# Layer 1's token list with exchanged matmul operands; low parts, normals and unit vectors on Pool; batch 0's turn one mixing tick behind its rows

### What does this kernel compute?

```python
x = L0_attn_x
xn = _layernorm(x)
x = x + linear_attention(xn) + _L0_ffn_ref(xn)      # 4 heads of 32; 8 experts, top 2, hidden 256
xn = _layernorm(x)
x = x + softmax_attention(xn) + _L1_ffn_ref(xn)     # 16 heads of 64, ALiBi, causal, 2 null keys, l2-normed q and k;
return x                                            # 8 experts in 4 groups, 2 groups, top 2, inter 256
```

### Which lines change?

1. Layer 1's list: lanes and numbers change places in the 32 matmuls, so that the sum is 40x128. DVE copies it to SBUF, PE turns it (one transpose), and DVE converts it one step later than before. The loads of the tiles' rows and the tiles start one step later (`TILE0`).
2. On POOL instead of DVE: the low parts of layer 1's up weights (four of 128x1024), the normals of batches 4 to 7, and the unit vectors of batch 3.
3. At the start of layer 1, mixing ticks 7 to 12 go from steps -15 to -10 to steps -13 to -8, and batch 0's normals from step -16, ahead of tick 6 on DVE, to step -15, behind it.  PE turns batch 0's normals at step -13, ahead of that step's tick; so one mixing tick, in place of three, stands between.

```diff
-        b_source = [b_prT[:, 64:64 + SLOTS], b_gate[:, 256:256 + SLOTS]]
+        b_source = [b_prT[:, 64:64 + SLOTS], b_gate[:, 256 + P:256 + P + SLOTS]]
+        b_lanes = b_gate[0:SLOTS, 256:256 + P]
-        TILE0 = 3 * STEPS - 1
+        TILE0 = 3 * STEPS
-        ON_DVE = (0, 3)
+        ON_DVE = (0,)
-        MIX_AHEAD, MIX_STEP = 6, -STEPS
+        MIX_AHEAD = 6
+        MIX_AT = [-STEPS, -13, -12, -11, -10, -9, -8]
# POOL
+            def x1_normal(b):
+                pool.wait_ge(x1_r, 4)
+                pool.wait_ge(xn_set, b)
+                for i in range(T * b, T * b + T):
+                    ins = nc.gpsimd.tensor_scalar(xf_all[:, i], acc_all[:, i], rowmv[:, i, 0:1], rowr[:, 0, i:i + 1], ALU.subtract, ALU.mult)
+                ins.then_inc(xn_set, 1)
+            def split_up(c):
+                pool.wait_ge(up_hi[1], c + 1)
+                nc.gpsimd.tensor_tensor(quarter(up_l, c), raw_up(1, c), quarter(up_h, c).bitcast(F32), ALU.subtract).then_inc(up_lo[1], 1)
 ...
+                if 22 <= s < 26:
+                    x1_normal(s - 18)
+                if s - 1 in SPLIT_AT:
+                    split_up(SPLIT_AT.index(s - 1))
-                if s == SOURCE0 + 7:
+                if s == SOURCE0 + 8:
# every engine that mixes
-                if MIX_STEP <= s < MIX_STEP + B + 5 - MIX_AHEAD:
-                    mixing(MIX_AHEAD + s - MIX_STEP)
+                if s in MIX_AT:
+                    mixing(MIX_AHEAD + MIX_AT.index(s))
# DVE
                 if s == -STEPS:
                     x1(0)
                     x1_variances(0)
+                if s == 1 - STEPS:
+                    x1_normal(0)
                     x1_rhos(0)
-                    x1_normal(0)
-                if 22 <= s < 26:
-                    x1_normal(s - 18)
                 if s == SOURCE0 + 6:
                     slots(1)
+                    dve.wait_ge(lanes_read, 2 * CHUNKS)
+                    nc.vector.tensor_copy(lanes_room, b_lanes).then_inc(lanes_copied, 1)
+                if s == SOURCE0 + 7:
                     sources(1)
                     route1_part(15)
-                if s - 1 in SPLIT_AT:
-                    split_up(1, SPLIT_AT.index(s - 1))
# PE
-                    ins = nc.tensor.matmul(b_source[layer], lane_room(layer, q)[:, c], numbered[layer][:, k], start=(k == 0), stop=(k == 2 * TILES - 1),
-                                           skip_group_check=True)
+                    hot, number = lane_room(layer, q)[:, c], numbered[layer][:, k]
+                    ins = nc.tensor.matmul(b_lanes if layer else b_source[0], number if layer else hot, hot if layer else number,
+                                           start=(k == 0), stop=(k == 2 * TILES - 1), skip_group_check=True)
+            def turn_sources():
+                pe.wait_ge(lanes_copied, 1)
+                nc.tensor.transpose(b_source[1], lanes_room, ident[0:SLOTS, 0:SLOTS]).then_inc(lanes_turned, 1)
```

More of the change, by code:

```diff
@@ L212, in build @@
         dist = prb[0][:, 0]
+        lanes_room = fill[0:SLOTS].rearrange("p e i -> p (e i)")
         nk_sq = sq[0:NULL * H1, 0:2 * DH1].rearrange("p (a d) -> p a d", a=2)
@@ L269, in build @@
         lane_hit, lanes_read, named_set = sem("lane_hit"), sem("lanes_read"), sem("named_set")
+        lanes_copied, lanes_turned = sem("lanes_copied"), sem("lanes_turned")
         bias_added = sem("bias_added")
@@ L916, in _, with split_up @@
                 .then_inc(keep_set, 1)
[L919 to L927, removed]
+            def split_up(c):
+                dve.wait_ge(up_hi[0], c + 1)
+                nc.vector.scalar_tensor_tensor(out=quarter(up_l, c), in0=raw_up(0, c), scalar=rms_scale, in1=quarter(up_h, c).bitcast(F32),
+                                               op0=ALU.mult, op1=ALU.subtract).then_inc(up_lo[0], 1)
             def along(t, n):
@@ L1031, in sources @@
             def sources(layer):
-                dve.wait_ge(lanes_read, (layer + 1) * CHUNKS)
+                if layer:
+                    dve.wait_ge(lanes_turned, 1)
+                else:
+                    dve.wait_ge(lanes_read, CHUNKS)
                 nc.vector.tensor_copy(source[layer][:], b_source[layer]).then_inc(*routes[layer]("source"))
@@ L1046, in _ @@
             for c in range(2):
-                split_up(0, c)
+                split_up(c)
             dve.wait_ge(logit_set, B)
@@ L1196, in x1_normal @@
             def x1_normal(b):
+                if b == 0:
+                    dve.wait_ge(x1_r, 1)
                 for i in range(T * b, T * b + T):
@@ L1683, in route1 @@
                     sources(1, q)
+                if s == SOURCE0 + 7:
+                    turn_sources()
                 if 12 in route_at(s):
```

### Where does the old version spend its time?

One profiled execution on the slowest core, in us unless ns is written; L12 is line 12 of the kernel. 1 busy time (PEld: TensorE's weight loads), 2 busy tenths in 40 slices (PEclk: granted clock), 3 DMA queues, 4 the chain that ended last, 5 costly groups with the idle time before them and its releaser, 6 DMA issues.

```text
span 698.5 us, 13423 instructions
## 1 busy us (share of the span) xinstructions
PE 609.3 (87%) x3791; PEld 478.7 (69%) x3791; DVE 428.5 (61%) x1542; ACT 433.4 (62%) x1197; POOL 333.7 (48%) x290
## 2 busy tenths in 40 slices
PE   2447989976899898889999999999999999998897
PEld 1445778764667776667777777777777777766566
DVE  5764546456777666767656655555565566576643
ACT  3802867425876768655467777777776777766452
POOL 3528752225878534233144444554455433788600
PEclk9998999988899989979989999999999999999789
DMA  9501222400111013000000100010001100021100
GB/s 307 178 15 47 76 77 62 162 20 1 31 31 31 2 34 89 1 0 2 1 20 23 29 24 16 24 31 24 17 23 33 23 9 12 25 61 50 46 1 9
DMA packets 26326, 29.13 MB, mean 42 GB/s; under 512 B 3920, under 2 KB 22384, under 8 KB 25744
## 3 DMA queue, kind: packets, MB, share of 16 engines
q1 hardware_dynamic: 21680, 18.89, 8.5%
q0 software_dynamic: 4576, 9.38, 5.7%
HBM read 19.94 MB, written 8.32 MB: 40 GB/s over the span
## 4 chain that ended last, share of the span: by engine, by line
PE 66%; DVE 14%; issue 7%; POOL 6%; ACT 3%; DMA 2%; another core or an unknown queue 1%; SPq 0%; DVEq 0%; ACTq 0%; POOLq 0%
PE b_upB L1771 10%; PE b_last L1786 9%; PE b_upB L1758 5%; PE b_last L1651 4%; PE b_rest L1835 4%; PE b_rest L1626 4%; PE b_rest L1585 3%; POOL rn L554 2%; PE b_upA L1450 2%; PE b_rest L1806 2%; PE b_upA L1704 2%; PE b_last L1450 2%; PE b_upA L1451 2%; PE b_upA L1452 2%; POOL taken L601 2%
## 5 line engine op out<-in xcount | busy, mean ns | idle before, releaser
L847 ACT ACTIVATE prb<-prb,mneg 128x130 f32<-128x130 f32 (+1 forms) x256 | 115.1, 451 | 110.1 <-DVE mneg L1393 103.7
L1393 DVE CUSTOM_DVE_ANT_0 prb<-b_upB,bias 128x130 f32<-128x130 f32 (+1 forms) x256 | 84.3, 357 | 149.9 <-PE b_upB L1771 141.4
L554 POOL TENSOR_TENSOR rn<-ss,halves 128x8 f32<-128x8 f32 x64 | 108.1, 1691 | 132.2 <-DVE ss L1331 131.6
L495 POOL DMA_INDIRECT moe_buf<-normal_rows,source x79 | 79.2, 1003 | 123.5 <-PE b_rest L1738 74.9
L1771 PE MATMUL b_upB<-qkT 64*128 64x258 f32 (+1 forms) x512 | 99.5, 389 | 14.8 <-DVE mneg L1393 9.0
L1786 PEld LDWEIGHTS b_last<-v,prT_all 128*128 128x128 f32 x768 | 103.6, 198 | 11.8 <-DVE qs_all L1379 4.9
L1786 PE MATMUL b_last<-v,prT_all 128*128 128x64 f32 x768 | 104.4, 274 | 2.9 <-DVE qs_all L1379 2.9
L1771 PEld LDWEIGHTS b_upB<-qkT 64*128 64x128 f32 x512 | 50.1, 193 | 44.8 <-issue 22.0
L856 ACT ACTIVATE prT_all<-b_rest 128x512 f32<-128x512 f32 (+1 forms) x128 | 61.2, 478 | 7.4 <-PE b_rest L1835 6.6
L1835 PE MATMUL b_rest<-cst,prb 128*128 128x128 f32 x384 | 64.6, 278 | 0.3 <-issue 0.3
L1835 PEld LDWEIGHTS b_rest<-cst,prb 128*128 128x128 f32 x384 | 48.7, 153 | 20.4 <-issue 19.9
(11 more groups left out here) (321 smaller groups left out, 1308.3 us busy)
## 6 DMA issues: line engine op xcount, KB each, us to landing
expert_rows<-moe_buf SPq DMA_DIRECT2D x20, 128.0 KB
expert_rows<-moe_buf SPq DMA_DIRECT2D x39, 64.0 KB
bias<-w_up SPq DMA_DIRECT2D x1, 2048.0 KB, 9.6
down<-w_dn SPq DMA_DIRECT2D x2, 1024.0 KB, 10.1
moe_buf<-w_up SPq DMA_DIRECT2D x4, 512.0 KB, 4.0
moe_buf<-normal_rows,source POOLq DMA_INDIRECT x79
qk<-x SPq DMA_DIRECT2D x8, 128.0 KB, 4.1
v<-w_qk SPq DMA_DIRECT2D x1, 1024.0 KB, 11.9
```

Source lines behind the costliest of these rows:

```text
L495: nc.gpsimd.indirect_dma_start(out=room, out_offset=None, in_=normal_rows[layer], in_offset=bass.IndirectOffsetOnAxis(ap=source[layer][:, ...
L554: nc.gpsimd.tensor_tensor(rn[hs], ss[hs], halves[:], ALU.pow).then_inc(pool_root, 1)
L847: nc.scalar.activation(prb[k % 3][:, i, 0:n], prb[k % 3][:, i, 0:n], ACT.Exp, scale=-1.0, bias=mneg[:, qt, h:h + 1], accum_out=lsum[:, qt, ...
L1393: nc.vector.tensor_tensor_reduce(prb[k % 3][:, i, 0:n], b_sim[i][:, 0:n], bias[:, h, KEYS - n:KEYS], 1.0, FMAX, ALU.add, ALU.min, mneg[:, ...
```

### What were the times without the change?

| what | value |
|---|---|
| three runs, median (lowest to highest) | 706.15 us (699.28 to 707.43) |
| the profiled execution's own time | 700.29 us |
| its span in the trace | 698.5 us |
| busy: PE, ACT, DVE, POOL | 609.3, 433.4, 428.5, 333.7 us |
| chain that ended last: PE, DVE, issue, POOL | 66%, 14%, 7%, 6% of the span |

### What was predicted before the run?

PE was taken to bound the kernel, but only nearly, with waits on DVE and a clock falling behind them. The terms summed to 10 us off the undisturbed 700, a little more off the median: 693 us, range 684 to 702.

### Faster or slower?

Run time went down by 2.7%.

| what | before | after |
|---|---|---|
| median (lowest to highest), 4 runs each | 703.76 us (699.28 to 707.43) | 685.42 us (682.39 to 686.45) |
| span of the profiled execution | 698.5 us | 680.5 us |
| mean granted clock of it | 0.951 | 0.969 |
| busy: PE, ACT, DVE, POOL | 609.3, 433.4, 428.5, 333.7 us | 597.2, 433.8, 418.3, 355.4 us |
| chain that ended last: PE, DVE, issue, POOL | 66%, 14%, 7%, 6% | 69%, 13%, 7%, 3% |

The kernel is faster: ratio 0.9733, interval 0.9672 to 0.9795.

What follows compares the result with a forecast made beforehand.

Steps and rivals of the forecast that it cites:

- The exchanged list is near a wash on PE: Layer 1's list: PE still streams 32 matmuls, so almost nothing gained; copy, transpose and later tiles cost perhaps 1 us.
- The start of layer 1 gains 4 to 5 us: PE's 3.93 us wait on DVE falls to about 1.3, 2.6 gained; about 2 us more if the clock holds.
- DVE's relief gains 6 us: From 195 to 360 us, DVE loses over 7.6 us of work; PE's 11.6 us waits shrink 4, clock gives 2.
- POOL has room: Pool takes DVE's moved work, at 0.79 us a normal; it is busy 22 of 70 us from 265 to 335.
- The feared outcome: Around steps 21 to 26 Pool's in-order queue comes late; PE stalls some 4 us in each of four steps: 712 us.
- The undisturbed kernel takes 700 us: Whole kernel: the base time of 700 us from which the forecast took its summed gain of 10 us.

### Why the forecast of the time held and its reasons did not

The main cause of the gain is the change to layer 1's token list: its matmuls with exchanged operands, and the steps on the finished list one step later. With that part alone the kernel took 691.1 us, beside 707.6 us for the kernel before. With everything but that part it took 697.5 us, where the whole change run beside it took 688.7. The forecast was 693 us in a range of 684 to 702, and 685.4 us was measured; a time within 2% was held likelier (0.58) than the gain of over 2% that came (0.38).

Layer 1 runs in numbered steps, told here by PE's place in them. PE builds the list with matmuls between steps 41 and 45. Then DVE finishes it, in the kernel before ahead of the scores that PE waits for at step 46.

- *The exchanged list is near a wash on PE, and copy, transpose and later tiles cost 1 us.* This step failed. What it priced was about right: at full clock a group of the list's matmuls takes 1.94 us for 1.98, and with the exchange steps 41 to 49 took 36.7 us, 0.7 more than with the old operands in the same schedule. But it left two things out. First, finishing the list a step later takes this work out of DVE's queue ahead of those scores. PE's wait of 2.04 us went, and steps 45 to 49 took 15.3 us with the later schedule and the old operands, for 20.2. Some 0.9 us of that is the wait; most of the rest is the half clock (0.83) behind it, and the clock fell there in three of six profiled executions without the later schedule and in none of five with it. Second, in five of seven profiled executions whose list matmuls streamed 40 columns, as in the kernel before, the clock fell to half during the list itself: four of them took 28.6 to 28.7 us and one 22.2 from step 41 to 45, for 20.6 at full clock. With 120 or 128 columns streamed it fell in none of four. In all, steps 41 to 49 took 36.7 to 37.0 us with the list's part, and 40.8 to 48.8 in the six executions without it. Which of the two things counts more is not settled. With the old operands put back in the whole change the median was 695.8 us for 688.7, but the ratios to the kernel before, 0.9848 and 0.985, are the same.
- *The start of layer 1 gains 4 to 5 us.* Somewhat oversized. PE's wait fell from 3.93 to 1.31 us, as forecast (about 1.3). The way from that wait to the first scores became 1.8 to 3.1 us shorter with this part alone. In the whole change the half-speed stretch did not vanish but moved: the clock rose from 0.83 to 0.98 from 145 to 165 us and fell from 0.83 to 0.79 from 165 to 195.
- *DVE's relief gains 6 us, 4 of waits and 2 of clock.* Oversized. At equal full clock, steps 21 to 37 took 59.2 us with it and 60.6 without: 1.4 us; batch 3's unit vectors on POOL add 0.6 us later. PE's waits for scores and null parts fell by 2.4 us, from 11.6 to 9.2, and not by 4. The other 5.3 us gained there in the profiled execution are clock. A run that left this work on DVE had that gain as well, and another execution of the whole change did not: 65.1 us at a clock of 0.87.
- *POOL has room.* It held: the normals took 0.80 us (0.79 forecast), the low parts 2.38 us on POOL for 1.22 on DVE, and no wait of PE on POOL's normals exceeded 0.2 us. The feared outcome, POOL stalling PE by 4 us in each of four steps, 712 us in all, did not come.
- *The undisturbed kernel takes 700 us.* The base of the sum was the profiled execution, 700.3 us, while the medians lay at 703.8 to 707.7 us. That execution had kept its clock in the list, so it hid what the list costs in others.

That the time fell inside the range is in part luck: the list's term had the wrong sign and DVE's was three times too large, and the two errors partly offset each other. Luck is also in the profiled pair itself. Of its 18.0 us, 5.3 between steps 21 and 37, 3.3 after step 97 and 1.2 in layer 0 are not shown to come from the change. About 13 of the 18.0 us are clock: PE spent 68.3 us at half clock before and 42.0 after, and half of the difference is saved where PE sets the pace.

The Trainium skill, page "TensorE: Matmul & The Clock Gate", section "What's actually happening", says that half speed is the gate's default and activity releases it. The traces show two speeds: eight matmuls of 128x64 took 1.00 us in one stretch and 1.81 us behind a wait in another. But they differ from that rule too: the clock was 0.70 over a stretch in which PE was busy 28.4 of 28.6 us, so activity alone did not hold it up. The same section says that the same kernel ramps differently from run to run; here the kernel before ran between 692.5 and 712.0 us in 23 executions.

Open: why the clock fell in the list in some executions and not in others with the same operands, what the exchange and the later schedule are each worth, and what the parts outside the list gain by themselves: their median was 9.1 us under that of the kernel before, their ratio 0.9989 (0.9919 to 1.006).

### What carries over to other kernels?

Before summing terms, ask whether the profiled execution is a usual one: read where its clock is below 1.00, and compare its time with the median. Price a wait of PE with the half-speed work that may follow it, and rank waits by that. Here the list's part alone, which took away a wait of 2.04 us (one of 0.90 came in its place), gained 4.2 us in those steps where the clock had fallen behind the wait, and some 0.9 us where it had not; moving 7.6 us of work off DVE gained 1.4 us. Compare variants stretch by stretch at equal granted clock, and profile a variant more than once before a stretch's gain is put down to it.

### What did the hardware show that was not expected?

PE's clock can be low with PE busy: with the start of layer 1 alone changed, it was 0.70 over the 28.6 us in which the list is built, though PE was busy 28.4 of them and in the 15 us ahead had no wait over 0.85 us. The list's groups of matmuls took 3.01 and 3.63 us and later 1.98 us. With the same columns streamed three times, so more work, that stretch took 20.7 us in the one execution profiled, and ten executions lay within 699.1 to 705.0 us. A group of 16 matmul records took 2.04 us with 120 columns and 1.98 with 40, so the columns streamed hardly set its length. A wait did not always bring the clock down: with only low parts and normals moved to POOL the wait of 2.04 us at step 46 was still there, and steps 45 to 49 ran at full clock, 16.9 us. POOL's power on 128x8 elements took 1.68 us on average and its normals of 128x128 only 0.80 us.
